# Recurrence on one core: halves in pieces of 768 and 256 columns, deltas between sums in another order, one identity product less, loop body of 128 steps

**Trace summary.** The page is one execution under the profiler, slowest core; times in us unless marked ns, Lnnn a source line. Parts: engine busy times, 40 slices in busy tenths (PEclk is TensorE's granted clock), DMA queues, the critical chain, the costliest instruction groups (busy, mean ns, idle before and its releaser), DMA issues. The chain is left out here.

```text
span 6518.5 us, 119551 instructions
## 1 busy us (share of the span) xinstructions
PE 5280.2 (81%) x35420; PEld 2910.4 (45%) x35420; DVE 4660.4 (71%) x7307; ACT 3537.7 (54%) x6232; POOL 3932.5 (60%) x3099
## 2 busy tenths in 40 slices
PE   5777777667776699959999999999999985767777
PEld 2333333245554233325555555555555543545554
DVE  7999999969887444446666666666666663359887
ACT  4555555523333356556666676776666664423333
POOL 4555555545554222248888888888888874545554
PEclk8888888888888799979999999999999996778888
DMA  0000000000000233321111111111111114400000
GB/s 13 7 7 7 7 7 7 3 19 13 10 13 18 87 87 93 87 87 29 28 28 29 29 36 30 28 29 29 28 28 29 29 36 88 90 24 10 13 10 10
DMA packets 564316, 205.93 MB, mean 32 GB/s; under 512 B 405880, under 2 KB 533050, under 8 KB 563514
## 3 DMA queue, kind: packets, MB, share of 16 engines
q1 hardware_dynamic: 561410, 194.55, 12.0%
q10 hardware_dynamic: 2304, 4.22, 0.2%
HBM read 110.51 MB, written 92.07 MB: 31 GB/s over the span
## 5 line engine op out<-in xcount | busy, mean ns | idle before, releaser
L1496 POOL TENSOR_TENSOR rc_faded<-rc_state,rc_dc 128x512 f32<-128x512 f32 x2048 | 2130.6, 1059 | 357.2 <-ACT rc_state L1585 318.6
L1527 DVE TENSOR_TENSOR rc_arg<-rc_faded,rc_ps 128x512 f32<-128x512 f32 x2048 | 1357.3, 684 | 723.7 <-PE rc_ps L1616 679.0
L1585 ACT ACTIVATE rc_state<-rc_arg 128x512 f32<-128x512 f32 x2048 | 1257.7, 628 | 745.3 <-DVE rc_arg L1527 742.3
L292 POOL TENSOR_TENSOR ss_prod<-ss_state,ss_c_all 128x512 f32<-128x512 f32 x512 | 658.3, 1296 | 540.4 <-ACT ss_c_all L315 285.9
L1625 PE MATMUL rc_ps<-rc_ident 128*128 128x128 f32 x5120 | 846.8, 296 | 0.0
L1625 PEld LDWEIGHTS rc_ps<-rc_ident 128*128 128x128 f32 x5120 | 650.6, 191 | 426.6 <-issue 426.6
L1616 PE MATMUL rc_ps<-rc_delta,rc_kt 32*128 32x256 f32 x8192 | 737.8, 429 | 41.5 <-DVE rc_delta L1519 41.5
L680 POOL TENSOR_TENSOR f_pv<-f_s,f_v 128x2048 f32<-128x2048 f32 x128 | 576.8, 4506 | 249.5 <-ACT f_s L719 249.3
L1607 PE MATMUL rc_ps<-rc_state,rc_kq 128*32 128x256 f32 x8208 | 645.3, 389 | 80.3 <-ACT rc_state L1585 59.3
L945 PE MATMUL f_ps<-f_qk,f_ident 128*128 128x256 f32 x2048 | 566.9, 439 | 98.2 <-DVE f_qk L825 95.3
L389 DVE TENSOR_TENSOR_SCAN ss_state<-ss_dA,ss_ps 128x512 f32<-128x512 f32 x512 | 619.7, 1213 | 0.5
(11 more groups left out here) (249 smaller groups left out, 8207.6 us busy)
## 6 DMA issues: line engine op xcount, KB each, us to landing
sq_d<-rc_delta SPq DMA_DIRECT2D x2048, 8.0 KB
rc_vc<-v_d SPq DMA_DIRECT2D x408, 64.0 KB, 2.5
v_d<-pr_parts SPq DMA_DIRECT2D x384, 64.0 KB
po_s<-sq_d SPq DMA_DIRECT2D x128, 128.0 KB, 3.3
rc_kc<-k_d SPq DMA_DIRECT2D x35, 256.0 KB, 2.7
rc_qc<-q_d SPq DMA_DIRECT2D x35, 256.0 KB, 2.9
rc_dc<-d_d SPq DMA_DIRECT2D x34, 256.0 KB, 3.4
f_xt<-x SPq DMA_DIRECT2D x32, 256.0 KB, 2.8
```

The lines of the kernel that those rows point to most:

```text
L292: pool.tensor_tensor(prod[:, k % RP, :], state[:, k % RS, :], c_all[:, n % RC, :], ALU.mult).then_inc(prod_ready, 1)
L1496: pool.tensor_tensor(faded[:, h, p, :].rearrange("p (g v) -> p g v", v=RV), state[:, h, p, :].rearrange("p (g v) -> p g v", v=RV), bc(dc[: ...
L1527: nc.vector.tensor_tensor(arg[:, h, p, :].rearrange("p (b w) -> p b w", b=2), faded[:, h, p, :].rearrange("p (b w) -> p b w", b=2), ps[:, ...
L1585: act.activation(state[:, h, p, :], arg[:, h, p, :], ACT.Tanh).then_inc(state_ready, 1)
```

**Timings so far.**

- time, median of 3 runs: 6518.27 us (6517.11 to 6528.25)
- profiled execution: its own time: 6520.35 us
- profiled execution: its span: 6518.5 us
- first and last `own_part` of the recurrence: 2901.1 and 5360.7 us after the span's start

**Reference program.**

```python
def step(S, inp):
    k_t, v_t, q_t, d_t = inp
    kn = k_t / (jnp.linalg.norm(k_t, axis=-1, keepdims=True) + EPS_NORM)
    qn = q_t / (jnp.linalg.norm(q_t, axis=-1, keepdims=True) + EPS_NORM)
    retrieved = jnp.einsum('bhnv,bhn->bhv', S, kn)
    delta = v_t - retrieved
    S = jnp.tanh(d_t[..., None, None] * S + kn[..., None] * delta[..., None, :])
    Sq = jnp.einsum('bhnv,bhn->bhv', S, qn)
    out = Sq * (Sq * jax.nn.sigmoid(Sq))
    return (S, out)
_, outs = jax.lax.scan(step, S0, (kT, vT, qT, dT))
```

**Patch.** A half is cut into pieces of 768 and 256 columns instead of 512 and 512, in the decay, sum and tanh; the four groups of an update go to other PSUM banks, so that the three groups of the first piece are neighbours. On VectorE the order within a step becomes: sum of the first half's large piece, delta of the second half, sum of the first half's small piece, sum of the second half's large piece, delta of the next step's first half, sum of the second half's small piece. `keep_busy` makes 3 and 2 products instead of 4 and 3 (after `retrieve` of half 0 and half 1; two less in every other step, as before). The loop body of all engines but SyncE holds 4 x 32 steps and runs 4 times.

```diff
@@ -1379,9 +1379,10 @@
     PC = P // NC
     TL = 4
     XW = B // TL * RV
-    PW = 2 * XW
+    COLS = ((0, 3 * XW), (3 * XW, 4 * XW))
     PIECES = HH * 2
     GROUPS = SR // GRP
+    ROUNDS = 4
     KQ_LD, DV_LD = 16 * 2, 16 * (1 + PARTS * NC)
     with layer_scope(nc) as ctx:
         sb, sem = alloc(nc, ctx)
@@ -1390,15 +1391,15 @@
         sum_parts = sb("rc_sum_parts", [PARTS * PC, 2, PC], BF16)
         kq = sb("rc_kq", [P, SR, HH * TL, 2, J, J])
         kt = sb("rc_kt", [P, 2, GRP, HH, P])
-        state = sb("rc_state", [P, HH, 2, PW])
-        faded, arg = sb("rc_faded", [P, HH, 2, PW]), sb("rc_arg", [P, HH, 2, PW])
+        state = sb("rc_state", [P, HH, TL * XW])
+        faded, arg = sb("rc_faded", [P, HH, TL * XW]), sb("rc_arg", [P, HH, TL * XW])
         delta = sb("rc_delta", [P, 2, BLK, HH, XW])
         ident = sb("rc_ident", [P, P])
         neg_head, one_head = sb("rc_neg_head", [P, J]), sb("rc_one_head", [P, J])
         own8, own, key_rows = sb("rc_own8", [P, TL, 2, J]), sb("rc_own", [P, J]), sb("rc_key_rows", [P, 1])
         ps = ctx.enter_context(nc.psum_tensor("rc_ps", [P, 8, 512], F32))
         RB, TB = 6, 7
-        UB = ((0, 2), (0, 4))
+        UB = ((0, 1, 2, 4), (1, 2, 3, 5))
 
         pool_step, consts_ready, dve_step, masks_ready = sem("rc_pool_step"), sem("rc_consts_ready"), sem("rc_dve_step"), sem("rc_masks_ready")
         kq_in = [sem("rc_kq_in0"), sem("rc_kq_in1")]
@@ -1484,26 +1485,28 @@
             link(pool.affine_select(out=own8[:, :, :, :], in_=own8[:, :, :, :], compare_op=ALU.is_ge, fill=0.0, base=J - 1,
                                     pattern=[[32, TL], [16, 2], [J, J]], channel_multiplier=-1))
             pool.memset(kq[:, 0, :, :, :, :], 0.0).then_inc(consts_ready, 1)
-            with pool.Fori(0, T // SR) as i:
-                for s in range(SR):
-                    par = s // TCH
-                    if s % TCH == 0:
-                        pool.wait_ge(dv_in[par], i * DV_LD + DV_LD)
-                    for h in range(HH):
-                        for p in range(2):
-                            pool.wait_ge(state_ready, piece(i, s, h, p))
-                            g0 = h * B + p * (B // 2)
-                            pool.tensor_tensor(faded[:, h, p, :].rearrange("p (g v) -> p g v", v=RV),
-                                               state[:, h, p, :].rearrange("p (g v) -> p g v", v=RV),
-                                               bc(dc[:, par, g0:g0 + B // 2, s % TCH].unsqueeze(2), P, B // 2, RV),
-                                               ALU.mult).then_inc(faded_ready, 1)
+            with pool.Fori(0, T // SR // ROUNDS) as turns:
+                for i in (turns * ROUNDS + u for u in range(ROUNDS)):
+                    for s in range(SR):
+                        par = s // TCH
+                        if s % TCH == 0:
+                            pool.wait_ge(dv_in[par], i * DV_LD + DV_LD)
+                        for h in range(HH):
+                            for p in range(2):
+                                pool.wait_ge(state_ready, piece(i, s, h, p))
+                                c0, c1 = COLS[p]
+                                g0, g1 = h * B + c0 // RV, h * B + c1 // RV
+                                pool.tensor_tensor(faded[:, h, c0:c1].rearrange("p (g v) -> p g v", v=RV),
+                                                   state[:, h, c0:c1].rearrange("p (g v) -> p g v", v=RV),
+                                                   bc(dc[:, par, g0:g1, s % TCH].unsqueeze(2), P, g1 - g0, RV),
+                                                   ALU.mult).then_inc(faded_ready, 1)
 
         @block.vector
         def _(dve):
             link = Chain(dve, dve_step)
             for h in range(HH):
                 for p in range(2):
-                    nc.vector.memset(state[:, h, p, :], 0.0).then_inc(state_ready, 1)
+                    nc.vector.memset(state[:, h, COLS[p][0]:COLS[p][1]], 0.0).then_inc(state_ready, 1)
             dve.wait_ge(consts_ready, 1)
             link(nc.vector.tensor_reduce(out=own[:, :], in_=own8[:, :, :, :].rearrange("p x a m -> p m (x a)"), op=ALU.add, axis=AXX))
             link(nc.vector.tensor_reduce(out=key_rows[:, :], in_=own[:, :], op=ALU.add, axis=AXX))
@@ -1524,20 +1527,23 @@
 
                 dve.wait_ge(up_ps, piece(i, s, h, p))
                 dve.wait_ge(faded_ready, piece(i, s, h, p))
-                nc.vector.tensor_tensor(arg[:, h, p, :].rearrange("p (b w) -> p b w", b=2),
-                                        faded[:, h, p, :].rearrange("p (b w) -> p b w", b=2),
-                                        ps[:, UB[h][p]:UB[h][p] + 2, 0:XW], ALU.add).then_inc(arg_ready, 1)
-
-            with dve.Fori(0, T // SR) as i:
-                for s in range(SR):
-                    own_part(i, s, 0)
-                    add(i, s, 0, 0)
-                    own_part(i, s, 1)
-                    add(i, s, 0, 1)
-                    add(i, s, 1, 0)
-                    add(i, s, 1, 1)
-            for h in range(HH):
-                own_part(T // SR, 0, h)
+                c0, c1 = COLS[p]
+                n, b0 = (c1 - c0) // XW, UB[h][c0 // XW]
+                nc.vector.tensor_tensor(arg[:, h, c0:c1].rearrange("p (b w) -> p b w", b=n),
+                                        faded[:, h, c0:c1].rearrange("p (b w) -> p b w", b=n),
+                                        ps[:, b0:b0 + n, 0:XW], ALU.add).then_inc(arg_ready, 1)
+
+            own_part(0, 0, 0)
+            with dve.Fori(0, T // SR // ROUNDS) as turns:
+                for i in (turns * ROUNDS + u for u in range(ROUNDS)):
+                    for s in range(SR):
+                        add(i, s, 0, 0)
+                        own_part(i, s, 1)
+                        add(i, s, 0, 1)
+                        add(i, s, 1, 0)
+                        own_part(i, s + 1, 0)
+                        add(i, s, 1, 1)
+            own_part(T // SR, 0, 1)
 
         @block.scalar
         def _(act):
@@ -1574,23 +1580,24 @@
-            with act.Fori(0, T // SR) as i:
-                for s in range(SR):
-                            act.activation(state[:, h, p, :], arg[:, h, p, :], ACT.Tanh).then_inc(state_ready, 1)
+            with act.Fori(0, T // SR // ROUNDS) as turns:
+                for i in (turns * ROUNDS + u for u in range(ROUNDS)):
+                    for s in range(SR):
+                                act.activation(state[:, h, COLS[p][0]:COLS[p][1]], arg[:, h, COLS[p][0]:COLS[p][1]], ACT.Tanh).then_inc(state_ready, 1)
...
@@ -1606,17 +1613,17 @@
                 for x in range(TL):
                     last = nc.tensor.matmul(ps[32 * x:32 * x + 32, RB, 0:XW],
                                             kq[:, s % SR, h * TL + x, :, :, :].rearrange("p a m j -> p (a m j)"),
-                                            state[:, h, x // 2, x % 2 * XW:(x % 2 + 1) * XW], start=False, stop=True,
+                                            state[:, h, x * XW:(x + 1) * XW], start=False, stop=True,
                                             skip_group_check=True)
                 last.then_inc(r_ps, 1)
 
             def update(s, h):
 
                 for x in range(TL):
-                    last = nc.tensor.matmul(ps[:, UB[h][x // 2] + x % 2, 0:XW], kt[32 * x:32 * x + 32, s // GRP % 2, s % GRP, h, :],
+                    last = nc.tensor.matmul(ps[:, UB[h][x], 0:XW], kt[32 * x:32 * x + 32, s // GRP % 2, s % GRP, h, :],
                                             delta[32 * x:32 * x + 32, s // BLK % 2, s % BLK, h, :], start=True, stop=True,
                                             skip_group_check=True)
-                    if x % 2 == 1:
+                    if x >= TL - 2:
                         last.then_inc(up_ps, 1)
 
             def keep_busy(bank, n):
@@ -1641,27 +1648,28 @@
-            with pe.Fori(0, T // SR) as i:
-                for s in range(SR):
-                        keep_busy(UB[h2][1], (4 if h2 == 0 else 3) - (HH if s % GRP == 0 else 0))
+            with pe.Fori(0, T // SR // ROUNDS) as turns:
+                for i in (turns * ROUNDS + u for u in range(ROUNDS)):
+                    for s in range(SR):
+                            keep_busy(UB[h2][TL - 1], (3 if h2 == 0 else 2) - (HH if s % GRP == 0 else 0))
...
```

More of the change, by code:

```diff
@@ L1576, in _ @@
             copy_turned(0)
-            with act.Fori(0, T // SR) as i:
-                for s in range(SR):
[L1579 to L1584, removed]
-                            act.activation(state[:, h, p, :], arg[:, h, p, :], ACT.Tanh).then_inc(state_ready, 1)
[L1586 to L1593, removed]
+            with act.Fori(0, T // SR // ROUNDS) as turns:
+                for i in (turns * ROUNDS + u for u in range(ROUNDS)):
+                    for s in range(SR):
+                        grp, par = s // GRP, (s // TCH + 1) % 2
+                        if s % TCH == 0:
+                            n = 0
+                        for h in range(HH):
```

(40 more changed lines are left out.)

**Estimate beforehand.** The prediction took the chain of waits between TensorE and VectorE to bound the recurrence, not any engine. It summed 35 us from shorter steps and 45 us from fewer loop ends to 80 us, giving 6438 us, likely between 6370 and 6490.

**Outcome.** The kernel now needs 3.5% less time.

| | before | after |
|---|---|---|
| median | 6522.53 us (6517.11 to 6528.25, 4 runs) | 6296.25 us (6293.28 to 6298.62, 4 runs) |
| ratio | 1 | 0.9653, 95% interval 0.9636 to 0.9669 |
| span of the profiled execution | 6518.5 us | 6294.5 us |
| recurrence, first to last delta (1026 of them) | 2882.9 to 5360.7: 2477.8 us | 2880.7 to 5138.9: 2258.2 us |

The change takes 226 us off the kernel, and about 220 us of that lies in the recurrence. The first delta of before is at 2882.9 us: the 2901.1 us given with the profile before is that of the first delta after 2900 us, from which 1019 of the 1026 follow. The forecast was 6438 us, with a range of 6370 to 6490; the kernel is faster than that range allowed.

The account below looks back on a forecast made before the run.

Parts of the forecast that it names:

- The size of the step: Recurrence: a half of 2.26 to 2.34 us, a step of 4.52 to 4.68; 35 us less counted over 512 steps.
- The wait for three groups of the update instead of two: From update to sum in each half: 0.75 us with two groups wanted, up to 0.08 us added with three.
- The step of before: Steady step of the recurrence before the change: 4.67 us, delta to delta, as halves of 2.17 and 2.50 us.
- The larger piece eats most of what the order gives: Each half: the larger piece ahead of the delta eats most of the better order's and shorter PE queue's gain.
- The identity product: Delta to update on TensorE: 0.72 us behind identity products, 0.55 unobstructed; one less gives back up to 0.17 us.
- Loop ends: Ends of the recurrence's loop: about 67 us for 15, 4.5 each; twelve fewer worth 30 to 54 us, counted 45.
- The way to slower: TensorE idles more, its granted clock falls; at 0.2 us more a step, about 6575 us; chance of slower 0.06.

**Why the prediction was wrong.**

The direction, the place and the mechanism held; the gain of the step was sized at 35 us and measured as 180 us, so the kernel came out at 6296.25 us against 6438 forecast. The main cause of the measured gain is the shorter step of the recurrence: a clean step (two halves, with no loop end in it) fell from 4.727 to 4.375 us, 180 us in 512 steps, because after the change every half is the chain of delta, update, one large sum and next delta, 2.18 us, with neither the tanh nor a second sum in it, and of the identity products only 0.02 us in one half of four. Put in one after the other, the parts of the change gave 41 us (the longer body, 6481.35 us), 86 us (one identity product less, 6395.11 us) and 99 us (order and pieces together, 6296.25 us).

Point by point:

- **The size of the step, the step that failed.** The forecast priced a half as 0.55 us from delta to update, 0.75 to 0.83 from update to sum and 0.96 for a sum of 768 columns: 2.26 to 2.34 us. Measured: 0.55, 0.76 and 0.87. The term that was off most is the sum. Its duration is indeed 0.95 to 0.96 us, but an instruction that waits for nothing starts on VectorE about 0.08 us before the listed end of the one ahead, so what the chain pays is 0.87. The trace of before had this: a delta of 0.42 us started at 3493.07 and the next sum at 3493.41, 0.34 us later. The sum of 0.69 us at 3492.37 with a delta 0.70 us behind it, which I took as the pattern, was a delta that waited for `retrieve`, which ended at 3493.00 (rows of before not shown yet):

```profile
3492.39 0.61 PE L1607 MATMUL rc_ps<-rc_state,rc_kq 128*32 128x256 f32 x8
...
3493.41 0.68 DVE L1527 TENSOR_TENSOR rc_arg<-rc_faded,rc_ps 128x512 f32<-128x512 f32 x1
```

  With pieces of 512 columns in the changed kernel, where the trace lists that wait, the delta also starts 0.07 us after the end of `retrieve` (3489.08 after 3488.37 + 0.64). The 0.09 us by which the sum was overpriced is 0.09 x 2 x 512 = 92 us. The Trainium skill, Vector Engine (DVE) Microarchitecture Reference, section 5.2, has both terms: 1.0417 ns a column and about 75 ns for each instruction "after queue overlap"; an estimate from these figures is 0.875 us from start to start for a sum of 768 columns and 0.342 for the delta of 256, and the trace agrees with 0.87 and 0.34. The Trainium skill, VectorE: DVE Perf Modes, section The TRN2 errata, gives (N + 151) / 0.96 ns as the duration of such a sum, by which an estimate for 768 is 957 ns, and the trace agrees with 0.95 to 0.96 us: that is the duration listed for one instruction, not the distance to the next.
- **The wait for three groups of the update instead of two** was given up to 0.08 us. It cost 0.01 (0.76 against 0.75 us), about 30 us less in all than the middle of the forecast.
- **The step of before** was read from one step, 4.67 us. Steps alternated, 4.67 and 4.78 us, with a mean of 4.727, so about 29 us of gain (0.057 x 512) was not on the account. 92, 30 and 29 make 151, and 8 come off because a step after the change is 4.36 and 4.39 us by turns, 4.375 in the mean and not 2 x 2.18: 143, where 180 - 35 = 145 us were missing.
- **"The larger piece eats most of what the order gives"** fell with it. On top of the longer body and the fewer products (6395 us), order and pieces together gave 99 us. With the pieces of 768 and 256 but the old order the kernel took 6456 us, with the new order but pieces of 512 and 512 it took 6563 us: each of the two without the other is slower than neither. A delta ahead of the second sum makes that sum and its tanh late. With 512 columns they then take 0.68 and 0.63 us and set the half at 2.44 us, with 256 columns 0.41 and about 0.3 us behind the first tanh, and `retrieve` waits for nothing.
- **The identity product** was foreseen as a relief of up to 0.17 us where products stood ahead of an update, and the forecast's 0.55 us contained it. Taken out of the kernel before alone it gave about 75 us; put back into the changed kernel it cost 62 us, by an update 0.24 us late in one half of four.
- **Loop ends**, counted at 45 us, came out near: the longer body alone gave 40 to 41 us (6481 us), with the clean step unchanged, and the traces give 40 us between before and after. That is in part luck, as the working behind it was not right. It had 67 us for 15 ends, 4.5 each, from 4.80 us a step over the stage, which leaves out the first seven deltas (it is 2477.8 / 512 = 4.84), against a steady step of 4.67, where the mean is 4.727. From 2900 us on the 15 ends cost 54 us, 3.6 each, so twelve would be 43; the three ends left cost more, 14 us or 4.8 each.
- **The way to slower**, a lower granted clock with less filling, did not come: its mean over the profiled execution was 0.906 before and 0.905 after, with 0.99 before and 1.00 after inside the recurrence (2950 to 5100 us).

Not settled: what the engines do in the 2.5 to 3 us of "issue" (idle time in which an engine waits for nothing that the profile shows) at a loop end. No run here varied that wait by itself. The Trainium skill, Runtime: NRT & Kernel Launch, section Instruction fetch mechanics, says that a taken branch to a place outside the fetched window has to fetch it before execution goes on. That would fit a gap that TensorE shows at the loop end after the change (2.81 us) and VectorE at the 15 loop ends before (37.1 us in 15 times), and that does not come within the straight body of 128 steps; the fetch itself is not seen in these traces.

**What to carry to other kernels.**

In a chain across engines, add distances from start to start and not durations, and take each from a row in which the later instruction waited for nothing else. When two engines hand work to and fro, cut the pieces so that what the partner needs next stands directly behind the one piece it depends on, and what is left after it is short: an order and a cut that belong together can each be a loss alone. Filler work on an in-order engine is on the path as soon as it outlasts the partner's answer, so its amount has to be set anew whenever the loop gets shorter.

**What the runs showed that I had not expected.**

- The cut alone or the order alone costs much: with the longer body and one identity product less throughout, against 6395 us with neither, 6456 us with the cut and 6563 us with the order, and 6296 us with both.
- A loop end costs more than its gap. After 2.8 us without work TensorE ran its update at 1.24 us instead of 0.71 (granted clock 0.50 of full speed for the 6.5 us that followed), so that the next half took 3.06 us instead of 2.18; ends cost 3.6 us each in the kernel before and 4.8 after.
- POOL, busy 2029 of 2150 us in the middle of the recurrence after the change (94%), was still not what a step waited for: from 2900 us on VectorE's sums waited 1017 times for TensorE, 593.3 us in all, and not once for POOL. But its four decays of a step, 1060 ns each in the mean, take 4.24 us of the 4.375, so making this chain still shorter can give little over 0.1 us a step before POOL sets the time (an estimate from these two numbers).
